# Three products of a two-layer convolution kernel on 32-bit values in place of 16-bit halves

## What was changed

The key-value product, the depthwise convolution and the attention product take 32-bit operands directly, in one product each. The halves kh, kl, vh, vl, th, tl, vkh and vkl are gone, with the instructions that made them; ScalarE scales the keys in place in kv, and the factor 1/(KS*N) moves from vkh to the copy of the attention product out of PSUM. The values (dt, vd, dq) and the taps (gt, gd, tz) hold one 32-bit value where they held two 16-bit halves.

```diff
-            gd = nc.dram_tensor("gd", (C, 2, GT), F16).ap()
+            gd = nc.dram_tensor("gd", (C, GT), F32).ap()
...
-        dt = sb("dt", [P, 2, QC, 2, QW, BLK], F16)
+        dt = sb("dt", [P, 2, QC, QW, BLK])
...
-                    last = act.activation(kh[:, par, j], kv[:, par, j, 0:C], ACT.Copy, scale=kr[:, par, j:j + 1])
-                last.then_inc(kh_ok, 1)
-
-            def values_high(s, par):
...
-                act.activation(vh[:, par, :, 0:C], kv[:, par, :, C:2 * C], ACT.Copy).then_inc(vh_ok, 1)
+                    last = act.activation(kv[:, par, j, 0:C], kv[:, par, j, 0:C], ACT.Copy, scale=kr[:, par, j:j + 1])
+                last.then_inc(kx_ok, 1)
...
-            def keys_low(s, par, g):
-                dve.wait_ge(kh_ok, 2 * s + g + 1)
-                for j in range(*PARTS[g]):
-                    last = dve.scalar_tensor_tensor(kl[:, par, j], kv[:, par, j, 0:C], kr[:, par, j:j + 1], kh[:, par, j],
-                                                    ALU.mult, ALU.subtract)
...
-            def values_low(s, par):
-                dve.wait_ge(vh_ok, s + 1)
-                dve.tensor_tensor(vl[:, par, :, 0:C], kv[:, par, :, C:2 * C], vh[:, par, :, 0:C], ALU.subtract).then_inc(vl_ok, 1)
...
-                for a, t in enumerate((vh, vl)):
-                    for px, blocks, cols in ((slice(0, P), slice(1, NB), slice(1, NB)),
-                                             (slice(0, P // 2), slice(0, 1), slice(NB, NB + 1)),
-                                             (slice(P // 2, P), slice(0, 1), slice(0, 1))):
-                        last = dve.tensor_copy(dt[px, par, :, a, :, cols],
-                                               t[px, par, blocks, 0:C].rearrange("p j (q c) -> p q c j", c=QW))
+                for px, blocks, cols in ((slice(0, P), slice(1, NB), slice(1, NB)),
+                                         (slice(0, P // 2), slice(0, 1), slice(NB, NB + 1)),
+                                         (slice(P // 2, P), slice(0, 1), slice(0, 1))):
+                    last = dve.tensor_copy(dt[px, par, :, :, cols],
+                                           kv[px, par, blocks, C:2 * C].rearrange("p j (q c) -> p q c j", c=QW))
...
-                    products(pe, pv[c][:, 0:C + 1], [t for j in range(NB) for t in pairs(
-                        kh[:, par, j, ch], kl[:, par, j, ch], vh[:, par, j, 0:C + 1], vl[:, par, j, 0:C + 1])], v_full[c])
+                    products(pe, pv[c][:, 0:C + 1], [(kv[:, par, j, P * c:P * c + P], kv[:, par, j, C:2 * C + 1])
+                                                     for j in range(NB)], v_full[c])
...
-                src = bass.AP(gd.tensor, gd.offset + u * TC * 2 * GT, [[1, P], [GT, 2 * TC], [1, 2 * P]])
-                sp.dma_start(tz[:, u % TB].rearrange("p c a n -> p (c a) n"), src).then_inc(t_in[u % TB], 16)
+                src = bass.AP(gd.tensor, gd.offset + u * TC * GT, [[1, P], [GT, TC], [1, 2 * P]])
+                sp.dma_start(tz[:, u % TB], src).then_inc(t_in[u % TB], 16)
...
-                    terms = []
                     for b in range(2):
-                        high, low = [tz[:, u % TB, ch % TC, a, P * b:P * b + P] for a in range(2)]
-                        terms += pairs(high, low, dq[:, q % 2, :, 0, ch % QW, b:b + NB], dq[:, q % 2, :, 1, ch % QW, b:b + NB])
-                    for i, (w, m) in enumerate(terms):
-                        last = pe.matmul(bank[:, k * B * NB:(k + 1) * B * NB], w, m, start=(i == 0 and k == 0),
-                                         stop=(i == len(terms) - 1), skip_group_check=True)
+                        last = pe.matmul(bank[:, k * B * NB:(k + 1) * B * NB], tz[:, u % TB, ch % TC, P * b:P * b + P],
+                                         dq[:, q % 2, :, ch % QW, b:b + NB], start=(b == 0 and k == 0),
+                                         stop=(b == 1), skip_group_check=True)
...
-            def query_low(s, h):
-                dve.wait_ge(th_ok, 2 * s + h + 1)
-                dve.tensor_tensor(both(tl, h), both(tf, h), both(th, h), ALU.subtract).then_inc(tl_ok, 1)
...
-                products(pe, pa[job[0]][:, 0:HP[h + 1] - HP[h]], [t for c in range(CC) for t in pairs(
-                    vkh[:, c, ch], vkl[:, c, ch], pixels(th, c, h), pixels(tl, c, h))], a_full[job[0]])
+                products(pe, pa[job[0]][:, 0:HP[h + 1] - HP[h]], [(vk[:, par, c, ch], pixels(tf, c, h)) for c in range(CC)],
+                         a_full[job[0]])
```

More of the change, by code:

```diff
@@ L117, in mk_conv_preact @@
             hd = nc.dram_tensor("hd", (B, P, 2, CC, IMG * RW), F16).ap()
-            vd = nc.dram_tensor("vd", (QC, P, B, 2 * QW * BLK), F16).ap()
+            vd = nc.dram_tensor("vd", (QC, P, B, QW * BLK), F32).ap()
             kd = nc.dram_tensor("kd", (B, P, CC, C + 1), F32).ap()
-            gd = nc.dram_tensor("gd", (C, 2, GT), F16).ap()
+            gd = nc.dram_tensor("gd", (C, GT), F32).ap()
             od = nc.dram_tensor("od", (B, QC, P, NB * QW), F32).ap()
@@ L675, in keys_and_values @@
         dr = sb("dr", [P, CC, TAPS])
-        dw = sb("dw", [P, CC, TAPS])
-        dh = sb("dh", [P, CC, TAPS], F16)
-        gt = sb("gt", [P, CC, 2, GT], F16)
+        gt = sb("gt", [P, CC, GT])
         mt = sb("mt1", [P, B * CC, 2])
@@ L689, in keys_and_values @@
         hl = sb("hl", [P, 2, CC, ROWS, RW], F16)
-        kv = sb("kv", [P, 2, NB, 2 * C])
+        kv = sb("kv", [P, 2, NB, 2 * C + 2])
         ks = sb("ks", [P, NB, C], F16)
@@ L711, in keys_and_values @@
             "mv_ok", "mt_ok", "sd_ok", "rt_ok", "hf_ok", "hh_ok", "hl_ok")]
-        kf_ok, ksq_ok, kq_ok, kn_ok, kr_ok, kh_ok, kl_ok = [sem(n) for n in (
-            "kf_ok", "ksq_ok", "kq_ok", "kn_ok", "kr_ok", "kh_ok", "kl_ok")]
-        vh_ok, vl_ok, dt_ok, vk_ok, dv = [sem(n) for n in ("vh_ok", "vl_ok", "dt_ok", "vk_ok", "dv")]
+        kf_ok, ksq_ok, kq_ok, kn_ok, kr_ok, kx_ok = [sem(n) for n in (
+            "kf_ok", "ksq_ok", "kq_ok", "kn_ok", "kr_ok", "kx_ok")]
+        dt_ok, vk_ok, dv = [sem(n) for n in ("dt_ok", "vk_ok", "dv")]
         block = ctx.enter_context(nc.Block())
@@ L749, in store_values @@
                     dst = vd[:, :, bass.ds(s, 1)].rearrange("q p z m -> p (q z) m")
-                sp.dma_start(dst, dt[:, par].rearrange("p q a c j -> p q (a c j)")).then_inc(d_out[par], 16)
+                sp.dma_start(dst, dt[:, par].rearrange("p q c j -> p q (c j)")).then_inc(d_out[par], 16)
             def store_product(s, par):
@@ L761, in _ @@
             sp.wait_ge(g_ok, 1)
-            sp.dma_start(gd.rearrange("(c p) a n -> p c a n", c=CC), gt[:, :, :, :]).then_inc(g_out, 16)
+            sp.dma_start(gd.rearrange("(c p) n -> p c n", c=CC), gt[:, :, :]).then_inc(g_out, 16)
             def slot(s, par, half, kind):
@@ L808, in keys_norm, with keys_scaled @@
                 act.activation(kn[:, a:b], kq[:, a:b], ACT.Sqrt).then_inc(kn_ok, 1)
-            def keys_high(s, par, g):
+            def keys_scaled(s, par, g):
                 act.wait_ge(kr_ok, 2 * s + g + 1)
                 for j in range(*PARTS[g]):
-                    last = act.activation(kh[:, par, j], kv[:, par, j, 0:C], ACT.Copy, scale=kr[:, par, j:j + 1])
-                last.then_inc(kh_ok, 1)
-            def values_high(s, par):
[L817 to L820, removed]
-                act.activation(vh[:, par, :, 0:C], kv[:, par, :, C:2 * C], ACT.Copy).then_inc(vh_ok, 1)
+                    last = act.activation(kv[:, par, j, 0:C], kv[:, par, j, 0:C], ACT.Copy, scale=kr[:, par, j:j + 1])
+                last.then_inc(kx_ok, 1)
             act.wait_ge(mv_ok, 1)
@@ L833, in slot @@
                 if before:
-                    keys_high(s - 1, 1 - par, 1)
+                    keys_scaled(s - 1, 1 - par, 1)
                 if kind in ("first", ""):
@@ L838, in slot @@
                     keys_norm(s, par, 0)
-                    values_high(s, par)
                     keys_norm(s, par, 1)
-                    keys_high(s, par, 0)
+                    keys_scaled(s, par, 0)
             slots(act, slot, 1)
@@ L856, in block_of @@
                 full(dve, k_full, job)
-                dve.scalar_tensor_tensor(kv[:, par, j], pk[job[0]][:, :], 1.0 / WS, bkb[:, :],
+                dve.scalar_tensor_tensor(kv[:, par, j, 0:2 * C], pk[job[0]][:, :], 1.0 / WS, bkb[:, :],
                                          ALU.mult, ALU.add).then_inc(k_free[job[0]], 1)
@@ L870, in keys_scale @@
                 dve.reciprocal(kr[:, par, a:b], kr[:, par, a:b]).then_inc(kr_ok, 1)
-            def keys_low(s, par, g):
-                dve.wait_ge(kh_ok, 2 * s + g + 1)
-                for j in range(*PARTS[g]):
-                    last = dve.scalar_tensor_tensor(kl[:, par, j], kv[:, par, j, 0:C], kr[:, par, j:j + 1], kh[:, par, j],
-                                                    ALU.mult, ALU.subtract)
-                if g:
-                    last.then_inc(kl_ok, 1)
             def norm_low(s, par):
@@ L885, in norm_low @@
```

(98 more changed lines are left out.)

## What the kernel has to compute

```python
qkv = jnp.einsum('bchw,oc->bohw', x, qkv_w) + qkv_b[None, :, None, None]
q, k, v = jnp.split(qkv.reshape(B, 3 * d, N), 3, axis=1)
q, k = _feature_map(q), _feature_map(k)          # t = (relu(t) + eps)^2, divided by its norm over the channels
z = jnp.einsum('bd,bdn->bn', jnp.mean(k, axis=2), q)[:, None, :] + EPS
vkT = jnp.einsum('bin,bjn->bij', v * scale, k * scale)       # key-value product
attn = jnp.einsum('bij,bjn->bin', vkT, q) / z                # attention product
attn = attn / rms * norm_w[None, :, None]                    # rms of attn over the channels
dw = lax.conv_general_dilated(v_img, dwc_w, ..., feature_group_count=d)   # depthwise, 5x5
y = attn + dw + dwc_b
return jnp.einsum('bdhw,cd->bchw', y, proj_w) + proj_b[None, :, None, None]
```

## Where the time went without the edit

| | before |
|---|---|
| median of 3 runs | 3112.29 us (3110.16 to 3114.24) |
| profiled execution, its own time | 3111.14 us |
| span in the profile | 3109.4 us |
| busy: TensorE (PE), weight load (PEld) | 2402.4 us, 1598.4 us |
| busy: VectorE (DVE), ScalarE (ACT), GpSimd (POOL) | 1953.7 us, 1438.4 us, 299.6 us |
| DMA | 639.44 MB, mean 206 GB/s |

### One profiled run, no edit

How to read it: one execution, slowest core, us unless ns; L and a number is a source line. 1 busy time by engine, 2 the same in 40 slices (tenths; PEclk the granted TensorE clock), 3 DMA queues, 4 the chain that set the end, 5 groups by cost and what they waited for, 6 DMA issues and landing times. The chain is left out here.

```text
span 3109.4 us, 58175 instructions
## 1 busy us (share of the span) xinstructions
PE 2402.4 (77%) x22608; PEld 1598.4 (51%) x22608; DVE 1953.7 (63%) x3336; ACT 1438.4 (46%) x2472; POOL 299.6 (10%) x188
## 2 busy tenths in 40 slices
PE   0039999999999999957676776765665899999998
PEld 0036666666666666623343343334655566666665
DVE  8955556565656556468888888881111466666666
ACT  2234334252433334136565565550111677777775
POOL 2312212131312212100000000000000000000000
PEclk9979999999999999978888888887887999999999
DMA  9976666666666666333433334429998544544553
GB/s 393 419 282 213 228 213 241 222 230 237 225 225 230 236 216 237 122 125 125 141 129 128 133 129 131 138 92 276 347 353 281 190 167 168 190 173 170 181 183 109
DMA packets 310201, 639.44 MB, mean 206 GB/s; under 512 B 14736, under 2 KB 195472, under 8 KB 308880
## 3 DMA queue, kind: packets, MB, share of 16 engines
q1 hardware_dynamic: 293968, 560.29, 53.2%
q0 software_dynamic: 16064, 76.55, 6.3%
HBM read 459.15 MB, written 177.64 MB: 205 GB/s over the span
## 5 line engine op out<-in xcount | busy, mean ns | idle before, releaser
L605 PE MATMUL pc<-xh,wdh 128*128 128x392 f16 x1536 | 512.4, 334 | 48.2 <-DVE wdl L507 33.3
L507 DVE SCALAR_TENSOR_TENSOR wdl<-pm,wdh 128x512 f16<-128x512 f32 x384 | 264.7, 690 | 402.0 <-ACT wdh L453 394.6
L605 PE MATMUL pc<-xh,wdl 128*128 128x392 f16 x1536 | 511.9, 333 | 0.8 <-issue 0.8
L605 PE MATMUL pc<-xl,wdh 128*128 128x392 f16 x1536 | 512.1, 333 | 0.0
L453 ACT ACTIVATE wdh<-pm 128x512 f16<-128x512 f32 x384 | 227.3, 594 | 564.1 <-PE pm L592 564.1
L654 PE MATMUL pk<-wh,hh 128*128 128x512 f16 x448 | 200.0, 446 | 232.9 <-DVE kv L857 221.1
L592 PEld LDWEIGHTS pm<-bg,wr 128*128 128x128 f16 x9216 | 332.9, 100 | 87.2 <-DMA wr<-wpair 23.0
L592 PE MATMUL pm<-bg,wr 128*128 128x64 f16 x9216 | 346.0, 196 | 30.0 <-DMA wr<-wpair 29.8
L1105 PE MATMUL pq<-dq,tz 128*128 128x224 f16 x1536 | 183.3, 286 | 103.2 <-issue 80.2
L520 DVE SCALAR_TENSOR_TENSOR xg<-pc,xg 128x392 f32<-128x392 f32 x384 | 203.8, 559 | 77.2 <-PE pc L605 77.2
L1105 PEld LDWEIGHTS pq<-dq,tz 128*128 128x128 f16 x1536 | 157.2, 103 | 129.3 <-issue 82.0
(11 more groups left out here) (163 smaller groups left out, 4726.7 us busy)
## 6 DMA issues: line engine op xcount, KB each, us to landing
wr<-wpair SPq DMA_DIRECT2D x384, 512.0 KB, 4.3
vd<-dt SPq DMA_DIRECT2D x32, 1024.0 KB, 4.4
tz<-gd SPq DMA_DIRECT2D x16, 2048.0 KB, 22.3
dq<-vd SPq DMA_DIRECT2D x8, 4096.0 KB, 23.7
od<-ot SPq DMA_DIRECT2D x8, 3584.0 KB, 21.4
hq<-hd SPq DMA_DIRECT2D x32, 896.0 KB, 5.7
wt<-od SPq DMA_DIRECT2D x32, 896.0 KB, 4.7
xs<-in_x SPq DMA_DIRECT2D x32, 784.0 KB, 23.1
```

What stands on the lines that cost most here:

```text
L507: dve.scalar_tensor_tensor(wdl[:, H, :, u, :], pm[u % 4][:, :].rearrange("p (b m) -> p b m", b=GS), 1.0 / GSC, wdh[:, H, :, u, :], ALU.mul ...
L605: last = pe.matmul(pc[k][:, 0:NT], wk[:, H, i, u, :], xk[:, i, c, k, dy:dy + IMG, :], start=(c == dy == 0 and wk is wdh and xk is xh), sto ...
```

## On the chip

The edit saved 9.6% of the run time.

The changed kernel takes 2814.03 us (median of 4 runs, 2811.19 to 2816.04) against 3111.22 us before on the same chip: a ratio of 0.9045, 95% interval 0.9029 to 0.906. The profiled execution has a span of 2813.2 us.

The account below looks back on a forecast made before the run. It took VectorE to bound the key/value stage, the DMA engines the depthwise stage and TensorE attention. Its terms summed as 3112 - 160 - 20 + 10 = 2942 us, with a range of 2895 to 2995 us.

Parts of the forecast that it names:

- VectorE bounds the key/value stage: Key/value stage: VectorE is the limit, busy 87 of 100 us, and loses 8.6 us of work an image.
- TensorE needs 15.1 us an image: Key/value stage: key-value product grows from 4.6 to about 6.1 us an image, beside 9 us of projection.
- 17.5 us an image, 160 us gone: Key/value stage: pace falls from about 22.6 to 17.5 us an image, 5 us times 32 images.
- The granted clock nearer 1 because TensorE waits less: Key/value stage: TensorE's granted clock rises from 0.83 to nearer 1, as TensorE waits less.
- The slower outcome: Whole kernel: 32-bit products leave the clock near 0.65, about 3190 us; chance of a slower kernel 0.03.
- 45 us for attention: Attention stage, within the slower case: 45 us more if the clock stayed near 0.65.
- Depthwise, 20 us less by a better transfer rate: Depthwise stage: DMA engines are full; taps move in runs of 1,024 B instead of 512 B, 20 us less.
- Attention, 10 us more: Attention stage: TensorE is the limit; product grows from 4.5 to about 5.3 us an image, 10 us more in all.
- won back: Attention stage: part of the dearer product is recovered because VectorE no longer makes tl ahead of the convolution TensorE awaits.

## Looking back

### Why the prediction missed

The main cause of the gain is that VectorE lost about 8.6 us of work an image in the key/value stage. Its loop had set the pace there at 23.0 us an image; without that work it fits behind TensorE's 15.1 us, and TensorE no longer waits. With VectorE's instructions put back as dead work beside the new 32-bit product the kernel took 3020.6 us instead of 2814.0, and from the first key-value product to the last 187 of the 247 us gained there came back. The 32-bit product is a cost: with three passes of 16-bit halves that were not made anew for each image, the kernel took 2794.1 us.

- **VectorE bounds the key/value stage: right.** The forecast that 8.6 us of its work would go is met: its busy time fell from 20.0 us an image (434.70 of 500 us, 23.0 us an image) to 11.4 us (264.69 of 350, 15.1).
- **TensorE needs 15.1 us an image: right.** Projection 9.06 us and product 6.07 us were measured. The product alone, forecast at 1.7 against 1.37 ns a column, took 6.07 against 4.6 us, which is 1.7 against 1.3 ns. The Trainium skill, "FP8 and Floating Point Precision", section "TensorE Precision Notes", says that a true FP32 product takes four passes through the array. The trace agrees: 14 products of 257 columns in 6.07 us are 0.43 us each, against 0.11 us for one pass of 16-bit halves.
- **17.5 us an image, 160 us gone: this step failed.** It gave VectorE about 13 us of work and 3 us of waiting for the key norms, 16 us together and so more than TensorE's 15.1 us, and put the pace another 1.5 us higher. The 13 us do not follow from the forecast's own figures (87% of 22.6 us, less 8.6 us, is 11.1 us); 11.4 us were measured, and the wait was 2.2 us. VectorE's loop without its waits for TensorE (0.9 us of a turn of 15.1 us) is 14.2 us. That is shorter than TensorE's work, so it added nothing: TensorE was busy 350 of 350 us, and the kernel's four PSUM banks let it run ahead by up to four blocks while VectorE waits. Putting one subtraction of 2.03 us an image back into VectorE's wait for the norms left the stage as long as it was (466.9 us from first to last product, both times). The period before was 23.0 us and not the 22.6 us of the forecast, too. The stage gained 260 us: 247.4 us from its first product to its last (714.3 to 466.9), about 8.0 us for each of 31 turns, and 12.6 us by a first product that starts earlier (1397.0 to 1384.4), whose parts are not known one by one.
- **The granted clock nearer 1 because TensorE waits less: right.** In this stage it went from 0.83 to 1.00, fell to 0.89 with the VectorE work put back, and was 1.00 with 16-bit halves and hardly a wait. It followed the waits and not the type of the operands. The slower outcome that the forecast named, a clock near 0.65 under 32-bit products, did not come: it was 0.92 in the depthwise stage and 1.00 in attention. (Its 45 us for attention are too few by its own terms: 5.3 us at 0.65 are 8.2 us, 3.7 more than 4.5, some 117 us over 32 images.) The Trainium skill, "Perfetto Trace Analysis", section "Optimization Strategies", says that when the matmul engine is idle waiting for others, the engines that block it are the ones to optimize. This case agrees: a matmul that is dearer by 1.4 us an image came with a stage that is shorter by 8.0 us.
- **Depthwise, 20 us less by a better transfer rate: right in size, 16.2 us measured.** A round of 32 channels fell from 34.4 us (2239.53 to 2273.95, store to store) to 32.2 us (1998.37 to 2030.54); the DMA share stays near 1 and the mean rate rose from 328 to 348 GB/s. In the DMA view of the stage, cut into 40 slices, a rate of about 290 GB/s came back in every round before, and about 348 GB/s after. No run changed the length of the taps' runs alone, so that cause is argued from the trace. TensorE's dearer products fitted below, busy 210.7 of 247.8 us.
- **Attention, 10 us more: wrong in sign, 20.0 us less measured.** The product was mis-sized in its old form: its twenty-four passes took about 4.9 us an image and not 4.5, so that the 32-bit form, at 5.37 us, costs some 0.5 us. And the part "won back" was the larger: TensorE's wait of 0.77 us for VectorE's convolution sum, ahead of its second transposes, is gone. With VectorE's subtraction tl put back into the attention stage the kernel took 2825.0 us, and the stage lost half of the 0.67 us an image that it had gained, though the trace shows that wait there only once, for 0.2 us; where the other half comes from is open.

### What to carry to other kernels

Price an exact product by all engines that it keeps busy. Three 16-bit passes are cheaper on TensorE than one 32-bit product (4.6 against 6.07 us here), but the halves have to be made, and where the engine that makes them sets the pace, the dearer product is the faster kernel. For the new pace take the longest of the engines' loops, each without its waits for the engine that it is compared with, and add stalls only where a chain of waits can be named. A wait that an engine's own loop brings about stays in: VectorE's 2.2 us for the norms that ScalarE makes from its latest values count into its 14.2 us, and with the cheaper product of ready 16-bit halves in place the stage ran at about that loop, 14.05 us an image.

### What the runs showed of the hardware

- A 32-bit product shows as two MATMUL and two weight-load records. At 257 columns the MATMUL records followed each other every 0.217 us (28 in 6.07 us), and the 128x128 loads of 0.189 us hid behind them: TensorE was busy without a gap.
- Scattering 256 elements a partition over 64 partitions took 729 ns with 16-bit elements and 396 ns with 32-bit elements; the copies of 1,536 elements took 1.75 and 1.73 us. So VectorE copied twice the bytes in no more time here; the spacing of the elements in dt changed with their type.
